# GroupNorm, Laplacian and 1x1 convolution in one kernel: order of TensorE's groups, place of small steps, and the start

## The edit

TensorE: even pairs keep their order (whole of a, b to b, b to a, a to b), odd pairs run it backwards, so that neighbouring pairs meet with the same group. One `sum_top` step stands beside b to b in every pair (before: none in pair 13, two in pair 14), and the `sum_bottom` group after pair 12 moves to after pair 11. ScalarE writes the b stream first in odd pairs. The sum over the 512 columns of the channel sums moves from a VectorE reduction to a ScalarE activation in place that accumulates. On VectorE the small steps of an image's first chunk are put between the steps of the 1/std computation, and the bias step goes behind the next `neighbours`. The first chunk's three passes run while image 0 is loading, for which the first edge row is loaded early and the constants one chunk later; TensorE adds up image 0 in four column groups (`sum_first`), and the matrix products that first fill the PSUM buffers read loaded data instead of the constants. The a-to-b weights of the b half are duplicated in the constants, so that the product of the means with the weights has four instead of five parts.

```diff
 TOP_STEPS = 2 * SUBS
-BOTTOM_AT = (1, 4, 8, 12)
-
-
-def top_steps(p):
-
-    img, j = divmod(p, 2 * SUBS)
-    steps = (0, 1) if j == 14 else (2,) if j == 15 else (j + 3,) if j < 13 else ()
-    return [(img + (2 if j > 13 else 1), k) for k in steps if img + (2 if j > 13 else 1) < B]
+TOP_EARLY = 3
+BOTTOM_AT = (1, 4, 8, 11)
+
+
+def top_step(p):
+
+    img, k = divmod(p + TOP_EARLY, TOP_STEPS)
+    return (img + 1, k) if img + 1 < B else None
...
+            outer_rows = x[0, SUBS * CHUNK:SUBS * CHUNK + EDGE].rearrange("(p n) -> p n", p=P)
+            for g in range(AHEAD):
                 load(g)
-            sp.dma_start(const[:, :], consts).then_inc(consts_loaded, 16)
-            for g in range(2, AHEAD):
-                load(g)
+                if g == 0:
+                    sp.dma_start(edges[:, 0, 0:ROW], outer_rows[:, 0:ROW]).then_inc(edges_loaded[0], 16)
+                if g == 2:
+                    sp.dma_start(const[:, :], consts).then_inc(consts_loaded, 16)
                 if g == SUBS - 1:
-                    load_edges(0)
+                    sp.dma_start(edges[:, 0, ROW:], outer_rows[:, ROW:]).then_inc(first_below_loaded, 16)
...
-                act.wait_ge(mixed_a, p + 1)
                 if p % (2 * SUBS) == 0:
                     act.wait_ge(bias_ready, img + 1)
-                act.activation(rows[:, 0:2], ps[:, p % 2, 0:2, :].rearrange("p t (r c) -> p t r c", c=W),
-                               ACT.Identity, bias=bias[:, img % 2, 0:1])
-                act.wait_ge(mixed_b, p + 1)
-                act.activation(rows[:, 2], ps[:, p % 2, 2, :].rearrange("p (r c) -> p r c", c=W),
-                               ACT.Identity, bias=bias[:, img % 2, 1:2]).then_inc(evacuated, 1)
+
+                def evacuate_a():
+                    act.wait_ge(mixed_a, p + 1)
+                    return act.activation(rows[:, 0:2], ps[:, p % 2, 0:2, :].rearrange("p t (r c) -> p t r c", c=W),
+                                          ACT.Identity, bias=bias[:, img % 2, 0:1])
+
+                def evacuate_b():
+                    act.wait_ge(mixed_b, p + 1)
+                    return act.activation(rows[:, 2], ps[:, p % 2, 2, :].rearrange("p (r c) -> p r c", c=W),
+                                          ACT.Identity, bias=bias[:, img % 2, 1:2])
+
+                if h == 0:
+                    evacuate_a()
+                    evacuate_b().then_inc(evacuated, 1)
+                else:
+                    evacuate_b()
+                    evacuate_a().then_inc(evacuated, 1)
 
             def store(g):
                 img, s = divmod(g, SUBS)
                 act.wait_ge(evacuated, 2 * (g + 1))
                 act.dma_start(out[g], flat(img, SUB * s, SUB)).then_inc(stored[g % AHEAD], 16)
 
+            def channel_sums(img):
+                act.wait_ge(xsum_ready, img + 1)
+                if img > 0:
+                    act.wait_ge(group_stats_ready, img)
+                act.activation(xsum[:, :], xsum[:, :], ACT.Identity,
+                               accum_out=sums[:, 0:1]).then_inc(channel_sums_ready, 1)
+
             def deviation(img):
                 act.wait_ge(neg_var_ready, img + 1)
                 act.activation(std, neg_var, ACT.Sqrt, scale=-1.0).then_inc(std_ready, 1)
 
             for k in range(STEPS):
                 statistics(0, k)
-            deviation(0)
+            channel_sums(0)
             act.wait_ge(bits_set, 1)
             seed(0)
             seed(1)
+            deviation(0)
             for k in range(EARLY):
...
+                if j == 12 and img + 1 < B:
+                    channel_sums(img + 1)
                 evacuate(p)
...
-                dve.tensor_reduce(sums[:, 1:4], partials[:, img % 2], AX.X, ALU.add)
-                dve.wait_ge(xsum_ready, img + 1)
-                dve.tensor_reduce(sums[:, 0:1], xsum[:, :], AX.X, ALU.add).then_inc(sums_ready, 1)
-
-            def variance(img):
-                dve.wait_ge(group_stats_ready, img + 1)
-                dve.tensor_copy(mean[:, 0:1], group_stats[:, 0, 0:1])
...
+            def means(img):
+
+                dve.wait_ge(group_stats_ready, img + 1)
+                dve.tensor_copy(mean[:, 0:1], group_stats[:, 0, 0:1])
+                dve.tensor_copy(mean[:, 1:3], group_stats[:, :, 0]).then_inc(mean_ready, 1)
+                dve.wait_ge(mean_ready, img + 1)
+                for n in range(2):
+                    m = mean[:, n + 1:n + 2]
+                    op = dve.scalar_tensor_tensor(out=neg_excess[:, n:n + 1], in0=m, scalar=m,
+                                                  in1=group_stats[:, n, 1:2], op0=ALU.mult, op1=ALU.subtract)
+                op.then_inc(neg_excess_ready, 1)
+                fill_sides(img)
+                dve.wait_ge(neg_excess_ready, img + 1)
+                dve.tensor_scalar(neg_var, neg_excess, 0.0, GN_EPS, ALU.min, ALU.subtract).then_inc(neg_var_ready, 1)
+
+            def scales(img):
+
+                dve.wait_ge(std_ready, img + 1)
+                dve.reciprocal(rstd0, std).then_inc(step, 1)
+                row = below(img)
                 dve.tensor_scalar(row[:, 1], row[:, 1], mean[:, 1:2], None, ALU.add)
+                dve.wait_ge(step, 4 * img + 1)
+                for n in range(2):
+                    r = rstd0[:, n:n + 1]
+                    op = dve.scalar_tensor_tensor(out=newton[:, n:n + 1], in0=r, scalar=r, in1=neg_var[:, n:n + 1],
+                                                  op0=ALU.mult, op1=ALU.mult)
+                op.then_inc(step, 1)
                 dve.tensor_scalar(row[CB:P, 2], row[CB:P, 2], mean[CB:P, 2:3], None, ALU.add).then_inc(pads_ready, 1)
+                dve.wait_ge(step, 4 * img + 2)
+                dve.tensor_scalar(newton_factor, newton, 0.5, 1.5, ALU.mult, ALU.add).then_inc(step, 1)
+                correct_first_q(img)
+                dve.wait_ge(step, 4 * img + 3)
+                dve.tensor_tensor(rstd, newton_factor, rstd0, ALU.mult).then_inc(step, 1)
+                dve.wait_ge(step, 4 * img + 4)
+                dve.tensor_tensor(mean_rstd, mean[:, 1:3], rstd, ALU.mult).then_inc(mean_rstd_ready, 1)
+                w = wts[:, img % 2, :]
+                dve.tensor_scalar(w[:, 0:C], const[:, 0:C], rstd[:, 0:1], None, ALU.mult)
+                dve.tensor_scalar(w[:, C:MIX], const[:, C + CB:CONST_MIX], rstd[:, 1:2], None,
+                                  ALU.mult).then_inc(weights_ready, 1)
...
-                    dve.wait_ge(mixed_b, 2 * (g - 1))
+                    dve.wait_ge(mixed_a, 2 * (g - 1))
...
+                if c == 1:
+                    neighbours(0)
+                    neighbour_sum(0)
+                    stencil(0)
             op.then_inc(first_sums_ready, 1)
             dve.wait_ge(first_sums_ready, 1)
-            neighbours(0)
             reduce_sums(0)
             dve.wait_ge(consts_loaded, 16)
             for g in range(NSUB):
                 img, s = divmod(g, SUBS)
                 if s == 0:
-                    variance(img)
-                neighbour_sum(g)
+                    means(img)
+                if g > 0:
+                    neighbour_sum(g)
                 if s == 0:
                     scales(img)
-                stencil(g)
+                if g > 0:
+                    stencil(g)
                 if s == 0:
                     correct_first(img)
-                    fill_pads(img)
-                    correct_first_q(img)
-                    total_bias(img)
                 if s == SUBS - 1 and img + 1 < B:
                     reduce_sums(img + 1)
                 if g + 1 < NSUB:
                     neighbours(g + 1)
+                if s == 0:
+                    total_bias(img)
...
+            def sum_first(c):
+
+                landed(pe, c)
+                for k in range(4):
+                    t, h = divmod(k, 2)
                     op = pe.matmul(xsum[SEL * k:SEL * (k + 1), :], const[:, CONST_SEL],
-                                   data(img, SUB * c + PAIR * h, PAIR)[:, 1], start=False, stop=False,
-                                   skip_group_check=True)
-                if n == len(BOTTOM_AT) - 1:
+                                   data(0, SUB * c + PAIR * h, PAIR)[:, t], start=c == 0, stop=c == SUBS - 1)
+                if c == SUBS - 1:
                     op.then_inc(xsum_ready, 1)
...
-                pe.matmul(top, w_aa, zt[:, 0], start=False, stop=False, skip_group_check=True)
-                pe.matmul(bottom, w_aa, zt[:, 1], start=False, stop=False, skip_group_check=True)
-                for part, n in ((slice(0, CB), 0), (slice(CB, P), CB)):
-                    pe.matmul(both[part, :], w_bb[part, n:n + CB], zt[part, 2], start=False, stop=False,
-                              skip_group_check=True)
-                for image_and_step in top_steps(p):
-                    sum_top(*image_and_step)
-                if j == 13 and img + 1 < B:
-                    group_averages(img + 1)
```

(114 more changed lines are left out.)

2 lines of the change are left out of this document (removed).

## What the kernel has to compute

```python
# x: (16, 192, 128, 128) float32; merge_w: (192, 192, 1, 1); merge_b: (192,)
def _gn(v, G=32, eps=1e-5):
    B_, C_, H_, W_ = v.shape
    g = v.reshape(B_, G, C_ // G, H_, W_)
    m = jnp.mean(g, axis=(2, 3, 4), keepdims=True)
    s = jnp.var(g, axis=(2, 3, 4), keepdims=True)
    return ((g - m) / jnp.sqrt(s + eps)).reshape(v.shape)

v = _gn(x)
lap = jnp.array([[0.0, -1.0, 0.0], [-1.0, 4.0, -1.0], [0.0, -1.0, 0.0]])
edges = depthwise_conv3x3(v, lap, padding=1)        # one Laplacian per channel
y = conv1x1(v + edges, merge_w) + merge_b
return x + y
```

## The kernel as it stood

| what | value |
|---|---|
| time, median of 3 runs | 1464.11 us (1464.0 to 1466.64) |
| the profiled execution: time, span | 1466.0 us, 1464.2 us |
| TensorE busy | 1436.7 us (98%) |
| VectorE busy | 1386.5 us (95%) |
| ScalarE busy | 1313.3 us (90%) |
| mean granted clock of TensorE | 0.994 of full speed |
| mean DMA rate | 285 GB/s over the span |
| `neighbours` (L386), `neighbour_sum` (L396), `stencil` (L403), mean of one | 3.318, 3.392, 3.391 us |
| chain that ended last, by engine | PE 92%, DVE 4%, DMA 2%, issue 1% |
| DVE L271, reduction of the channel sums, 128x512 | 0.68 us |
| first product of image 0; of image 1; of image 2 starts at | 54.26; 143.97; 232.04 us |

### One profiled run, no edit

One profiled execution on the slowest core, in us unless ns is written; L12 is line 12 of the kernel. 1 busy time (PEld: TensorE's weight loads), 2 busy tenths in 40 slices (PEclk: granted clock), 3 DMA queues, 4 the chain that ended last, 5 costly groups with the idle time before them and its releaser, 6 DMA issues.

```text
span 1464.2 us, 15696 instructions
## 1 busy us (share of the span) xinstructions
PE 1436.7 (98%) x5996; PEld 416.8 (28%) x5996; DVE 1386.5 (95%) x807; ACT 1313.3 (90%) x1538; POOL 0.2 (0%) x4
## 2 busy tenths in 40 slices
PE   6799999999999999999999999999999999999998
PEld 2223222232222323222232222323223232222322
DVE  2899999999999999999999999999999999999995
ACT  6799999999999899999999999899998999999664
POOL 0000000000000000000000000000000000000000
PEclk9899999999999999999999999999999999999999
DMA  9677787777778777777777778777777777875334
GB/s 399 253 298 293 284 318 278 301 287 309 291 269 322 294 295 296 295 296 289 310 280 303 305 271 317 296 282 298 303 294 286 310 274 292 314 283 231 165 137 175
DMA packets 39386, 417.00 MB, mean 285 GB/s; under 512 B 4368, under 2 KB 4368, under 8 KB 6544
## 3 DMA queue, kind: packets, MB, share of 16 engines
q1 hardware_dynamic: 20880, 211.53, 39.4%
q10 hardware_dynamic: 18432, 204.48, 33.2%
HBM read 211.52 MB, written 204.47 MB: 284 GB/s over the span
## 4 chain that ended last, share of the span: by engine, by line
PE 92%; DVE 4%; DMA 2%; issue 1%; SPq 0%; ACT 0%; DVEq 0%
PE ps L497 18%; PE ps L506 18%; PE ps L500 17%; PE ps L509 17%; PE ps L498 14%; PE xsum L450 4%; DMA edges<-x_dram 2%; DVE z L396 2%; DVE q L386 2%; PE xsum L442 1%; DVE z L403 0%; PE small L461 0%; PE small L477 0%; PE small L479 0%; PE small L478 0%
## 5 line engine op out<-in xcount | busy, mean ns | idle before, releaser
L396 DVE TENSOR_TENSOR z<-q 128x3104 f32<-128x3104 f32 x128 | 434.2, 3392 | 4.0
L403 DVE SCALAR_TENSOR_TENSOR z<-ring,z 128x3104 f32<-128x3104 f32 x128 | 434.1, 3391 | 3.8
L386 DVE TENSOR_TENSOR q<-ring 128x3112 f32<-128x3112 f32 (+1 forms) x128 | 424.7, 3318 | 0.3
L218 ACT COPY ps<-ring 128x1536 f32<-128x1536 f32 x256 | 374.0, 1461 | 22.8 <-ACT ring L230 0.7
L227 ACT ACTIVATE ring<-ps,bias 128x1024 f32<-128x1024 f32 x256 | 284.9, 1113 | 104.1 <-PE ps L507 104.1
L497 PE MATMUL ps<-z,wts 128*128 128x512 f32 x512 | 291.3, 650 | 4.1 <-DVE z L324 3.3
L507 PE MATMUL ps<-z,wts 64*128 64x512 f32 x512 | 289.6, 644 | 0.0
L506 PE MATMUL ps<-z,wts 64*128 64x512 f32 x512 | 289.6, 644 | 0.0
L500 PE MATMUL ps<-z,wts 64*64 64x512 f32 x1024 | 277.7, 618 | 0.0
L509 PE MATMUL ps<-z,wts 128*64 128x512 f32 x512 | 276.7, 621 | 0.0
L510 PE MATMUL ps<-z,wts 128*64 128x512 f32 x512 | 276.1, 620 | 0.0
(11 more groups left out here) (64 smaller groups left out, 579.6 us busy)
## 6 DMA issues: line engine op xcount, KB each, us to landing
ring<-x_dram SPq DMA_DIRECT2D x128, 1560.0 KB, 6.5
out_dram<-ring ACTq DMA_DIRECT2D x128, 1560.0 KB, 5.8
edges<-x_dram SPq DMA_DIRECT2D x16, 390.0 KB, 7.2
const<-consts_dram SPq DMA_DIRECT2D x1, 641.0 KB, 10.7
```

What stands on the lines that cost most here:

```text
L218: act.copy(ps[:, p % 2, :, :].rearrange("p t (r c) -> p t r c", c=W), rows).then_inc(seeded, 1)
L386: dve.tensor_tensor(q_rows(s, 1, whole)[:, :, 1:ROW], rows_of(img, r, whole)[:, :, 1:ROW], rows_of(img, r + 1, whole)[:, :, 0:ROW - 1], AL ...
L396: dve.tensor_tensor(z[:, g % 2, :, 1:ROW - 1], q_rows(s, 0, SUB)[:, :, 1:ROW - 1], q_rows(s, 1, SUB)[:, :, 2:ROW], ALU.add).then_inc(s_rea ...
L403: dve.scalar_tensor_tensor(out=zs, in0=rows_of(img, SUB * s, SUB)[:, :, 1:ROW - 1], scalar=5.0, in1=zs, op0=ALU.mult, op1=ALU.subtract).th ...
```

## Forecast, written ahead of the run

TensorE was taken to bound the steady part at 88.07 us per image, VectorE after the change. 1464 - 31 (15 images x 2.1) - 8 (start) = 1425 us, plus 2 for new waits: 1427 us, range 1416 to 1442.

## On the chip

Faster: a run takes 3.0% less time than it did.

The changed kernel takes 1420.63 us (median of 4 runs, 1420.29 to 1420.95) against 1465.11 us before (4 runs, the three of the table before and one more): a ratio of 0.9696, 95% interval 0.9679 to 0.9712, so 44.5 us less. The forecast was 1427 us, range 1416 to 1442.

What follows compares the result with a forecast made beforehand.

Steps and rivals of the forecast that it cites:

- reversed odd pairs save the change of tile form at 12 of 16 boundaries: TensorE, pair boundaries: 12 of 16 meet in the same form, saving 12 x 0.20 = 2.4 us per image.
- the top step of pair 14 is free in pair 13: TensorE: the second top step of pair 14, 0.88 us alone, costs nothing beside b to b in pair 13.
- VectorE becomes the bound, at 86.0 us per image: Steady part: TensorE needs about 84.8 us per image, VectorE about 86.0 us, so some 2.1 us per image are won.
- the gaps between small steps: VectorE, each image: shorter gaps between small steps save perhaps 0.2 us.
- The wait of 1.20 us for the mean products: VectorE, each image: this wait goes, taking its need from 88.07 to 86.9 us.
- the reduction: VectorE, each image: it loses the 0.68 us reduction, while ScalarE gets about 0.8 us more.
- the start gives 8 us: Kernel start: the first chunk's second and third pass leave the path, bringing the first product from 54.26 to about 46 us.
- 1.5 us of earlier channel sums: Kernel start: some 1.5 us from earlier channel sums, beside two stencil passes, help bring the first product forward.
- new waits add 2 us: Whole kernel: 2 us added for new waits where three engines run within 3 us of each other.
- the last image keeps its length: Kernel end: the last image is bound by VectorE in both kernels and keeps its length.
- The way to the other side: Image boundaries: 4 us waits with TensorE's clock falling, kernel about 1470 us; chance of slower 0.04.

## Afterwards

### Why the prediction was right, and where it was off

The main cause: before, TensorE set the time of an image (88.12 us). The change took about 3 us from TensorE's work per image (88.1 to 85.1 us). In the same change VectorE's part of an image lost its 1.2 us wait for the mean products and 1.3 us of work and gaps. Each image now takes 85.61 us, set by VectorE, with TensorE half a microsecond below. That is 35 of the 44.5 us; 8 us come from the start. Each half alone brings less: with the odd pairs put forward again the kernel took 1443.3 us, with TensorE's chain back at 97% of the span, so half of the gain was gone. With VectorE's list put back (small steps and the channel reduction) it took 1467.3 us, within 0.2% of the time before the change.

- **That reversed odd pairs save the change of tile form at 12 of 16 boundaries: right in kind, the size too high.** Forecast was 12 x 0.20 = 2.4 us per image. TensorE's busy time rose by 32.3 us with the odd pairs put forward, 2.0 us per image. The 0.20 us was read from the 128x128 product. It holds for the six boundaries that meet in that form; at the other six, which meet in the form of a to b, the first pass goes only from 0.58 to 0.43 us. That gives 6 x 0.20 + 6 x 0.15 = 2.1 us.
- **That the top step of pair 14 is free in pair 13: right.** With forward odd pairs and this step moved, an image took 87.13 us instead of 88.12 us; forecast was 0.88 us. The rest of that 0.99 us, such as the mean products in four parts instead of five, was not measured by itself.
- **That VectorE becomes the bound, at 86.0 us per image: right, 0.4 us too high.** It came to 85.61 us. The main term that was mis-sized is the gaps between small steps, put at "perhaps 0.2 us". With only the small steps put back an image took 0.5 us more where TensorE's clock stayed up, and 0.74 us more in the mean, since the clock fell behind three of 15 boundaries. The wait of 1.20 us for the mean products went as forecast, and the reduction was worth 0.59 us instead of 0.68. With these sizes the sum gives 88.07 - 1.20 - 0.59 - 0.5 = 85.8 us; the last 0.2 us stay open. The Trainium skill says in "VectorE: DVE Perf Modes", The DRAIN you can't avoid, that eight copies took the same time with a semaphore after each as with one after the last only, so that the semaphore costs nothing extra there. The rows of this kernel agree that signalling is free: a small step that sets a semaphore is followed 0.07 us later by one that does not need it. What costs is to wait for the result: then the next step starts after 0.18 to 0.20 us.
- **That the start gives 8 us: right, by another path than stated.** With the first chunk's passes put back behind the load the kernel took 1428.4 us, 7.8 us more. The first product was forecast at about 46 us and came at 47.83 us, because TensorE was still busy with the next image's top steps and the mean products. What counts is VectorE, which sets the pace: its next long pass starts at 46.18 us, and at 54.19 us with the passes put back. "1.5 us of earlier channel sums" was the wrong reason for its share: with the sums early and the passes late the first product still started at 54.29 us, as it had at 54.26 us. What had been late was VectorE's own small reduction, queued behind a 3.4 us pass.
- **That new waits add 2 us: they did not come.** VectorE waits for nobody in the steady part. These 2 us and 15 images at 0.4 us less, 6 us, less 1 us because the kernel before took 1465.1 us and not 1464, are about the 6 us between 1427 and 1420.6 us.
- **That the last image keeps its length: nearly.** From its small reduction to the end it takes 102.6 us instead of 103.9 us.
- **The way to the other side, waits at the boundary with TensorE's clock falling, did not happen here but is real.** It appears with VectorE's list put back: TensorE stood 1.2 us in pair 13 at each of 15 boundaries, the granted clock fell behind ten of them (to 0.57 over 3 us at one of them), and the kernel took 1467.3 us; the forecast for this way was 1470 us. What the prediction did not see is that the top step in pair 13 overwrites the channel sums and so waits for whoever reads them: ScalarE's early sum was priced as 0.68 us of VectorE's time only. Alone, the reduction put back costs 9.0 us (1429.6 us), little more than that price, and TensorE stands for at most 0.24 us; with the small steps put back as well, which alone cost 15.0 us (1435.7 us), the pair costs 46.7 us.

How much of these 46.7 us belongs to the fallen clock can be read from the images of that kernel. Behind the five boundaries where the clock stayed up, an image took 87.31 to 87.38 us; where it fell, 88.98 to 90.73 us, at a standstill that differs by less than 0.1 us. The falls make 1.4 of the 3.17 us per image; VectorE's longer list, with the waits that come without a fall, makes the other 1.7 us, of which 0.59 and 0.5 us are what the two parts cost alone. What stays open is why the clock stayed up behind five of 15 equal standstills, and why the standstill is 1.2 us only when both parts are undone.

### What to carry to other kernels

When two engines are both busy for nearly the whole time, price a change by the larger of the two demands after it, not by the sum of the savings: 2.0 us of TensorE's time per image bought 1.5 us, and only because VectorE's list shrank in the same change. Look for the spot where the two wait for each other in both directions (here pair 13, where TensorE needs a sum and VectorE needs a buffer): two delays that alone cost 0.6 and 0.7 us per image cost 3.2 us there together, nearly half of it through TensorE's fallen clock. Read such a loss image by image, since a mean hides that some boundaries lose the clock and others do not. Put independent small steps between dependent ones, and read small results early on an engine that has slack.

### What the runs showed of the hardware that was not expected

- Less work on TensorE made the kernel slower: without the bottom sums, 4 us per image less, it took 1425.2 us instead of 1420.6 us. At one boundary TensorE stood 1.6 us and ran six tiny products, and the granted clock was 0.52 in the 3.5 us behind it; the first product took 2.00 us instead of about 1.1 us.
- The granted clock fell behind short standstills of TensorE that were followed by six tiny products, but not each time. With VectorE's list put back the standstill was 1.17 to 1.25 us and the clock fell behind ten of 15 boundaries; with the small steps alone put back it was 0.47 to 0.56 us, and the clock fell behind three of 15. In the changed kernel it was at most 0.27 us, and the clock stayed at its upper level of 2.4 GHz at all 15.
- Two small VectorE steps that do not depend on each other start 0.07 us apart though each is shown as 0.15 us long, so busy times of small steps overlap; dependent ones start 0.18 to 0.20 us apart.
